# Reordering the sync queue's weight loads and leaving out waits that other waits imply, in a sandwich of a Mamba-2 mixer and six attention layers

## The chip, the cores and the metric

The kernel runs on one Trainium2 chip, on all 8 of its cores. Each core computes one sequence of the batch of 8 and loads its own copy of the weights; the cores don't exchange anything. The metric is the device time of the slowest core, in microseconds (us).

A core has five engines with a queue of instructions each: TensorE (PE, with its weight loads listed apart as PEld), VectorE (DVE), ScalarE (ACT), GpSimd (POOL) and SyncE (SP). SP computes nothing here: it issues the DMA transfers, which 16 DMA engines carry out. An engine's instructions run in the order in which they are written, and engines are held together by semaphores only: `then_inc` raises one, `wait_ge` holds the engine until it has reached a value.

## What is computed

```python
x = x + _layernorm(_L0_attn_ref(_layernorm(x), ...))     # Mamba-2 mixer, model width 128, 256 tokens per core
x = x + _layernorm(_L0_ffn_ref(_layernorm(x), ...))      # the six layers below

for i in range(DEPTH):                                   # DEPTH = 6
    x = attn_layer(shift_tokens(x), Wqkv[i], q_scale[i], k_scale[i], Wo[i]) + x
    x = ffn_layer(shift_tokens(x), ln_g[i], ln_b[i], W1[i], b1[i], W2[i], b2[i]) + x
```

`attn_layer` projects to q, k and v (16 heads of 64), normalises and rotates q and k, attends within windows of 32 tokens (own window and the one before) and projects back to 128. `ffn_layer` is a layer norm and a gated linear unit with a GELU, 341 wide. Everything is float32.

## The kernel before

**Units.** The mixer runs first (it takes about the first 27 us). The layers work on *units*: one layer and one tile of 128 tokens, so 12 units, n = 0 to 11, layer n // 2, tile n % 2. Each engine has a loop over *bodies*; body n holds the start of unit n, the middle of unit n - 1 and the end (output projection and FFN) of unit n - 2. The order within a body is written out by hand for each engine. So three units overlap, and a unit takes its turn about every 18 us.

**One unit's attention.** The q and k projections come in four chunks of 512 columns (L970 to L980), each squared by ACT (`squares`, L1239), rotated by DVE (`rotate`, L1407), summed per head (`head_sums`, L1414), finished by POOL (L883, L906) and transposed by PE (`transpose4`, L1017). PE computes the scores (`score`, L1048), DVE subtracts the maximum (L1440), ACT takes the exponential, PE transposes the result (`transpose_p`), ACT copies it out (`evac_p`, L1291), and PE multiplies with v (`attend`, L1077, in two groups of heads, g = 0 and 1). The end of the second group raises `pv_mm[1]`. DVE normalises (L1446, L1453), PE transposes (`transpose_o`) and applies the output projection (`out_proj`, L1100), which raises `f_mm` by its step F_OUT.

**The value copies.** `attend` reads v in windows that straddle two halves of the tile, so v is needed at other partitions than those at which it is computed. ACT writes v in two halves, b = 0 and 1 (`evac_v`, L1267), and after each half SP issues `value_copies(n, b)` (L762 to L771): three or four SBUF-to-SBUF transfers of 65 to 130 KB (`v_even`, `v_moved`). `attend(n, 0)` waits until all copies of both halves have landed (`copied`).

**Weights.** Five weight buffers hold two layers each, by the layer's parity: the q and k weights `wraw` (four pieces of 256 KB), `wv` (two of 256 KB), `wo` (two of 256 KB), `w1` (two of 170.5 KB) and `w2` (one of 192 KB). Pieces of a later layer go over the buffer of a layer that is done; each `..._piece` function first waits for the last reader. From layer 1 on the q, k and v weights are split in a high and a low part by ACT (`split_high`, L1214, and `split_v_high`, L1233) and POOL (L868, L877). `split_high` waits for all four pieces of its layer, `split_v_high` for both; in ACT's order `split_high(n, 0)` stands before `evac_p(n - 1, 0)`, and `split_v_high(n)` before `evac_v(n, 0)`.

**SP's order** sets when pieces start, and it is what the change rewrites: after the mixer's and the first layers' loads come the value copies of the 12 units, in order, with the pieces between them. All transfers of SP share one queue. L167, L172, L177, L183 and L187 are the issues of `wraw`, `wv`, `wo`, `w1` and `w2`.

**Waits.** An instruction carries one semaphore wait itself; further waits on it are short instructions of the same engine ahead of it (in the chain of waits they show as the engine's name with a q, as in DVEq L1413).

## Time and profile before

| | |
|---|---|
| time, median of 2 runs | 266.58 us (266.01 to 267.15) |
| the profiled execution's own time | 269.59 us |
| its span, slowest core (core 0) | 267.7 us |
| spans of the 8 cores | 261.1 to 267.7 us |
| busy: PE / DVE / ACT / POOL | 91% / 75% / 72% / 60% |
| issued by SP for the layers | 66 weight pieces (2581 KB a layer), 84 value copies |
| mean granted TensorE clock, core 0 | 0.993 of full |

The profile is of one execution, and its rows are of core 0 unless another core is named. Busy shares are means over the whole span; PE's is long because matrix multiplications overlap each other in the record. The time is the span of the slowest core and about 1.9 us around it. "Idle before, releaser" is the time that an engine stood idle ahead of an instruction, and what ended it. The chain of waits follows the work that ended last back to its start: it names the releaser that came last, even where another was only a little earlier.

### The profile page before, as it was taken

How to read it: one execution, taken by the hardware profiler on the slowest of the kernel's cores; microseconds unless marked ns; L12 is line 12 of the kernel's file. 1: busy time of each engine (PE TensorE's matmuls, PEld its weight loads, DVE VectorE, ACT ScalarE, POOL GpSimd, SP SyncE). 2: the span in 40 equal slices, each digit the busy share in tenths (PEclk: the TensorE clock that was granted, in tenths of full speed). 3: DMA queues.
4: the chain of work that ended last, by engine and by line, in shares of the span. 5: the costliest groups of instructions: out<-in, count | busy, mean ns of one | idle time of the engine just before them, and what ended most of it. 6: DMA issues, size and time to landing. Idle time of an engine off the chain costs nothing.

```text
span 267.7 us, 10503 instructions; the slowest of 8 cores (261.1 to 267.7 us)
## 1 busy us (share of the span) xinstructions
PE 242.4 (91%) x4306; PEld 183.0 (68%) x4309; DVE 200.4 (75%) x398; ACT 193.5 (72%) x402; POOL 160.4 (60%) x181
## 2 busy tenths in 40 slices
PE   6997885998889999899999999899999999899784
PEld 2764352676767877777777878767778787678553
DVE  2799844677867978868879779788698797896433
ACT  3594644397679789597896997986968868759454
POOL 5600695182994885768848948766688649157000
PEclk9999999799999999999999999999999999999999
DMA  6998047048165263283451551730313402202100
GB/s 122 217 273 253 10 96 182 7 117 196 47 154 142 49 185 82 47 190 86 153 140 52 139 145 46 178 82 4 93 40 116 132 12 63 62 2 61 44 12 10
DMA packets 17263, 27.06 MB, mean 101 GB/s; under 512 B 2752, under 2 KB 6720, under 8 KB 17216
## 3 DMA queue, kind: packets, MB, share of 16 engines
q1 hardware_dynamic: 17072, 26.33, 39.0%
q8 instruction: 34, 0.56, 1.0%
q14 instruction: 13, 0.11, 0.1%
q10 hardware_dynamic: 144, 0.07, 0.1%
HBM read 17.47 MB, written 0.13 MB: 66 GB/s over the span
## 4 chain that ended last, share of the span: by engine, by line
PE 39%; DVE 14%; DMA 12%; ACT 11%; issue 9%; POOL 8%; SPq 5%; POOLq 1%; DVEq 0%; ACTq 0%
PE psum L1017 8%; DMA v_moved<-v_tile 7%; PE psum L1077 7%; PE psum L1100 4%; POOL qk L906 4%; PE psum L1048 3%; ACT L192 3%; DVE ss L1414 3%; DMA wraw<-in_w_qk 2%; ACT gl L1330 2%; PE psum L976 2%; DVE qk L1407 2%; PE psum L1154 2%; PE psum L980 2%; PE psum L977 2%
## 5 line engine op out<-in xcount | busy, mean ns | idle before, releaser
L883 POOL TENSOR_TENSOR qk<-qk 128x512 f32<-128x512 f32 x48 | 61.1, 1281 | 17.9 <-DVE qk L1407 17.9
L1407 DVE TENSOR_TENSOR qk<-psum,tab 128x1024 f32<-128x1024 f32 x48 | 58.5, 1220 | 3.2 <-ACT sqr L1239 1.8
L868 POOL TENSOR_TENSOR wl<-wraw,wh 128x512 fp32r<-128x512 f32 x20 | 25.3, 1286 | 47.8 <-ACT wh L1214 47.8
L906 POOL TENSOR_TENSOR qk<-qk,rn 128x512 f32<-128x512 f32 x48 | 49.1, 1045 | 7.3 <-ACT rn L1254 7.3
L192 ACT ACT_TABLE_LOAD x29 | 37.2, 1283 | 1.7 <-PEq L1646 1.2
L1017 PE MATMUL psum<-first,qk 128*128 128x128 f32 x192 | 30.3, 282 | 3.9 <-POOL qk L906 1.6
L1414 DVE TENSOR_REDUCE ss<-sqr 128x8 f32<-128x512 f32 x48 | 31.5, 676 | 0.0
L1239 ACT ACTIVATE sqr<-psum 128x512 f32<-128x512 f32 x48 | 28.4, 592 | 2.7 <-PE psum L973 1.6
L1077 PEld LDWEIGHTS psum<-v_even,pT 64*32 64x32 f32 x768 | 16.6, 107 | 18.8 <-DMA v_moved<-v_tile 8.8
L1017 PEld LDWEIGHTS psum<-first,qk 128*128 128x128 f32 x192 | 20.9, 140 | 12.6 <-POOL qk L906 11.9
L1299 ACT COPY oT<-psum 128x512 f32<-128x512 f32 x24 | 14.1, 587 | 20.4 <-PE psum L1017 19.9
L1077 PE MATMUL psum<-v_even,pT 64*32 64x65 f32 x768 | 20.7, 227 | 7.2 <-DMA v_moved<-v_tile 4.7
L1432 DVE TENSOR_REDUCE mx<-psum 128x8 f32<-128x512 f32 x24 | 16.6, 692 | 10.4 <-PE psum L1048 10.1
L1291 ACT COPY pT<-psum 128x512 f32<-128x512 f32 x24 | 14.1, 587 | 14.0 <-PE psum L1017 13.8
L1100 PE MATMUL psum<-oT,wo 128*128 128x128 f32 x192 | 24.0, 278 | 0.0
L1100 PEld LDWEIGHTS psum<-oT,wo 128*128 128x128 f32 x192 | 22.9, 191 | 0.0
L1077 PE MATMUL psum<-v_moved,pT 64*32 64x65 f32 x384 | 20.6, 228 | 0.9 <-issue 0.9
L1048 PE MATMUL psum<-kT,qT 64*32 64x64 f32 x1536 | 20.6, 224 | 0.6 <-DVE qT L1426 0.6
L1077 PE MATMUL psum<-v_tile,pT 64*32 64x65 f32 x384 | 21.1, 229 | 0.0
L1048 PEld LDWEIGHTS psum<-kT,qT 64*32 64x32 f32 x1536 | 16.8, 105 | 5.7 <-issue 4.8
L1125 PE MATMUL psum<-fx,w 128*128 128x129 f32 (+1 forms) x144 | 19.2, 283 | 0.3 <-DVE fx L1484 0.3
L976 PE MATMUL psum<-wh,xh 128*128 128x512 f32 x40 | 18.4, 460 | 0.1
(178 smaller groups left out, 558.1 us busy)
## 6 DMA issues: line engine op xcount, KB each, us to landing
wraw<-in_w_qk SPq DMA_DIRECT2D x24, 256.0 KB, 5.4
v_even<-v_tile SPq DMA_DIRECT2D x24, 130.0 KB, 2.3
v_moved<-v_tile SPq DMA_DIRECT2D x24, 130.0 KB, 3.3
wv<-in_w_v SPq DMA_DIRECT2D x12, 256.0 KB, 5.2
wo<-in_w_o SPq DMA_DIRECT2D x12, 256.0 KB, 3.5
v_even<-v_tile SPq DMA_DIRECT2D x36, 65.0 KB, 3.0
w<-in_w SPq DMA_DIRECT2D x12, 170.5 KB, 3.8
w<-in_w SPq DMA_DIRECT2D x6, 192.0 KB, 3.2
```

The lines of the kernel that those rows point to most:

```text
L192: act.add_instruction(mybir.InstLoadActFuncSet(name=nc.get_next_instruction_name(), act_func_set_id=table_set, ins=[], outs=[]))
L868: nc.gpsimd.tensor_tensor(wl[:, layer % 2, qk_columns(k)], wraw[:, layer % 2, qk_columns(k)], wh[:, layer % 2, qk_columns(k)].bitcast(F32) ...
L883: nc.gpsimd.tensor_tensor(c, c, s[:, :, ::-1, :], ALU.add).then_inc(rope_added[k], 1)
L906: nc.gpsimd.tensor_tensor(h, h, w, ALU.mult).then_inc(qk_done[k], 1)
L976: nc.tensor.matmul(dst, xh[:, n % 2, :], w_hi, start=True, stop=False)
L1017: mm = nc.tensor.transpose(tr_bank[b][:, m * P:(m + 1) * P], blocks(m), ident[:, :])
L1048: mm = nc.tensor.matmul(score_bank[b][32 * j:32 * j + 32, 256 * g + 64 * m:256 * g + 64 * m + 64], qT[rows, t, 4 * g + m, WIN * j:WIN * j ...
L1077: mm = nc.tensor.matmul(score_bank[b][32 * j:32 * j + 32, m * VW:(m + 1) * VW], pT[rows, 4 * g + m, WIN * j:WIN * j + WIN], v, start=True, ...
L1100: mm = nc.tensor.matmul(f_bank[:, 0:P], wo[:, layer % 2, k, :], oT[:, k, :], start=(k == 0), stop=(k == PAIRS - 1), skip_group_check=True)
L1239: nc.scalar.activation(sqr[:, k, :], proj_bank[PJ["qk", n, k][0]], ACT.Square).then_inc(squared[k], 1)
L1407: nc.vector.tensor_tensor(qk[:, k, :, :].rearrange("p w (h d) -> p w h d", d=DH), src, table, ALU.mult).then_inc(roped[k], 1)
L1414: nc.vector.tensor_reduce(ss[:, 8 * k:8 * k + 8], sqr[:, k, :].rearrange("p (h d) -> p h d", d=DH), AX.X, ALU.add).then_inc(summed[k], 1)
```

## The change

It does two things.

1. SP's order. Layer 1's `wo`, `w1` and `w2` pieces are issued with the mixer's loads, behind layer 1's `wv`. In the layers, no piece is issued between the second half's value copies of a unit and the end of its `attend` (`pv_mm[1]`). Pieces go out right behind that point, behind F_OUT, or (one `wv` piece) between the two halves' copies. The waits for `qk_tr` and `proj_mm[3]` that timed pieces are gone.
2. Waits. In TensorE's, ACT's and DVE's programs, waits are left out that hold already whenever another wait of the same engine holds. The instructions and their order on those engines stay.

The diff, cut to its core (the waits that are left out of `transpose_o`, `out_proj`, `ffn_linear`, `stage_high`, `split_high`, `evac_v`, `evac_p`, `evac_o`, `subtract`, `normalise` and `hidden` are of the same kind as those shown):

```diff
@@ mixer_sync
         for half in range(2):
             load_v(sync, wts, loaded, w_v, 1, half)
+        for half in range(2):
+            load_o(sync, wts, loaded, w_o, 1, half)
+        for half in range(2):
+            load_w1(sync, wts, loaded, w_1, 1, half)
+        load_w2(sync, wts, loaded, w_2, 1)
@@ layers_sync
-        sync.wait_ge(proj_mm[3], 1)
         value_copies(0, 0)
-        sync.wait_ge(qk_tr[0], 1)
-        o_piece(1, 0)
-        o_piece(1, 1)
         value_copies(0, 1)
-        sync.wait_ge(qk_tr[3], 1)
-        w1_piece(1, 0)
-        w1_piece(1, 1)
-        w2_piece(1)
-        sync.wait_ge(f_mm, F_OUT)
-        raw_piece(2, 0)
-        raw_piece(2, 1)
+        sync.wait_ge(pv_mm[1], 1)
+        for k in range(4):
+            raw_piece(2, k)
         value_copies(1, 0)
-        sync.wait_ge(qk_tr[0], 2)
-        raw_piece(2, 2)
-        raw_piece(2, 3)
         value_copies(1, 1)
-        v_piece(2, 0)
-        v_piece(2, 1)
         for layer in range(1, DEPTH):
             n = 2 * layer
             sync.wait_ge(pv_mm[1], n)
+            if layer == 1:
+                v_piece(2, 0)
+                v_piece(2, 1)
             raw_piece(layer + 2, 0)
+            raw_piece(layer + 2, 1)
             sync.wait_ge(f_mm, N_F * (n - 1) + F_OUT)
-            raw_piece(layer + 2, 1)
-            raw_piece(layer + 2, 2)
+            if layer > 1:
+                raw_piece(layer + 2, 2)
+            o_piece(layer + 1, 0)
             value_copies(n, 0)
-            sync.wait_ge(qk_tr[0], n + 1)
             v_piece(layer + 2, 0)
             value_copies(n, 1)
-            sync.wait_ge(qk_tr[3], n + 1)
-            v_piece(layer + 2, 1)
             n = 2 * layer + 1
             sync.wait_ge(pv_mm[1], n)
-            o_piece(layer + 1, 0)
-            sync.wait_ge(f_mm, N_F * (n - 1) + F_OUT)
-            o_piece(layer + 1, 1)
+            if layer == 1:
+                raw_piece(3, 2)
             raw_piece(layer + 2, 3)
-            value_copies(n, 0)
-            sync.wait_ge(qk_tr[0], n + 1)
             w1_piece(layer + 1, 0)
             w1_piece(layer + 1, 1)
+            sync.wait_ge(f_mm, N_F * (n - 1) + F_OUT)
+            w2_piece(layer + 1)
+            o_piece(layer + 1, 1)
+            value_copies(n, 0)
+            v_piece(layer + 2, 1)
             value_copies(n, 1)
-            sync.wait_ge(qk_tr[3], n + 1)
-            w2_piece(layer + 1)
@@ TensorE
         def transpose4(use, blocks):
-            b, last = TR[use]
-            if last:
-                pe.wait_ge(tr_free[last[0]][last[2]], last[1] + 1)
+            b = TR[use][0]
...
             if g:
                 pe.wait_ge(shifted_down[0], 2 * n + 2)
-            elif n:
-                pe.wait_ge(normalised[1], 2 * n)
@@ ACT
         def squares(n, k):
             act.wait_ge(proj_mm[k], n + 1)
-            if n:
-                act.wait_ge(summed[k], n)
...
         def evac_qk(n, k):
             act.wait_ge(qk_tr[k], n + 1)
-            if n >= 2:
-                act.wait_ge(sc_mm[g], n - 1)
@@ DVE
         def rotate(n, k):
             dve.wait_ge(squared[k], n + 1)
-            if n:
-                dve.wait_ge(qk_tr[k], n)
...
         def head_sums(n, k):
-            dve.wait_ge(squared[k], n + 1)
-            if n:
-                dve.wait_ge(rn_steps[k // 2], 2 * n)
```

**Place 1: SP behind the first half's copies of unit 0** (before, from the two pieces that stand between the halves; L767 to L771 before and L772 to L776 now are the copies). Before:

```order
L177 DMA wo<-in_w_o 128x512 [waits qk_tr0]
L177 DMA wo<-in_w_o 128x512
L767 DMA v_even<-v_tile 64x520 [waits v_evac1]
L768 DMA v_even<-v_tile 32x520
L769 DMA v_moved<-v_tile 64x520
L771 DMA v_even<-v_tile 32x520
L183 DMA w<-in_w 128x341 [waits qk_tr3]
L183 DMA w<-in_w 128x341
L187 DMA w<-in_w 128x384
L167 DMA wraw<-in_w_qk 128x512 [waits proj_mm0,f_mm]
L167 DMA wraw<-in_w_qk 128x512 [waits proj_mm1]
```

Now:

```order
L772 DMA v_even<-v_tile 64x520 [waits v_evac1]
L773 DMA v_even<-v_tile 32x520
L774 DMA v_moved<-v_tile 64x520
L776 DMA v_even<-v_tile 32x520
L167 DMA wraw<-in_w_qk 128x512 [waits proj_mm0,pv_mm1]
L167 DMA wraw<-in_w_qk 128x512 [waits proj_mm1]
L167 DMA wraw<-in_w_qk 128x512 [waits proj_mm2]
L167 DMA wraw<-in_w_qk 128x512 [waits proj_mm3]
```

Two `wo` pieces ahead of the second copies and three `w` pieces behind them have moved to the loads of the mixer; layer 2's four `wraw` pieces now go out together at the end of unit 0's attention.

**Place 2: SP around the second half's copies of unit 1 and the `wv` pieces of layer 2.** Before:

```order
L167 DMA wraw<-in_w_qk 128x512 [waits proj_mm2,qk_tr0]
L167 DMA wraw<-in_w_qk 128x512 [waits proj_mm3]
L767 DMA v_even<-v_tile 64x520 [waits pv_mm1,v_evac1]
L768 DMA v_even<-v_tile 32x520
L769 DMA v_moved<-v_tile 64x520
L172 DMA wv<-in_w_v 128x512 [waits v_mm0]
L172 DMA wv<-in_w_v 128x512 [waits v_mm1]
L167 DMA wraw<-in_w_qk 128x512 [waits split_done0,pv_mm1]
```

Now:

```order
L772 DMA v_even<-v_tile 64x520 [waits pv_mm1,v_evac1]
L773 DMA v_even<-v_tile 32x520
L774 DMA v_moved<-v_tile 64x520
L172 DMA wv<-in_w_v 128x512 [waits v_mm0,pv_mm1]
L172 DMA wv<-in_w_v 128x512 [waits v_mm1]
L167 DMA wraw<-in_w_qk 128x512 [waits split_done0]
```

The `wv` pieces now wait for the end of unit 1's attention, which before only the `wraw` piece behind them did.

**Place 3: SP at an odd unit of a middle layer (unit 3), from the end of unit 2's attention on.** Before:

```order
L177 DMA wo<-in_w_o 128x512 [waits f_mm,pv_mm1]
L177 DMA wo<-in_w_o 128x512 [waits f_mm]
L167 DMA wraw<-in_w_qk 128x512 [waits split_done3]
L767 DMA v_even<-v_tile 64x520 [waits pv_mm1,v_evac0]
L768 DMA v_even<-v_tile 32x520
L769 DMA v_moved<-v_tile 64x520
L183 DMA w<-in_w 128x341 [waits f_mm,qk_tr0]
L183 DMA w<-in_w 128x341 [waits f_mm]
L767 DMA v_even<-v_tile 64x520 [waits pv_mm1,v_evac1]
L768 DMA v_even<-v_tile 32x520
L769 DMA v_moved<-v_tile 64x520
L187 DMA w<-in_w 128x384 [waits f_mm,qk_tr3]
```

Now:

```order
L167 DMA wraw<-in_w_qk 128x512 [waits split_done2,pv_mm1]
L167 DMA wraw<-in_w_qk 128x512 [waits split_done3]
L183 DMA w<-in_w 128x341 [waits f_mm] x2
L187 DMA w<-in_w 128x384 [waits f_mm]
L177 DMA wo<-in_w_o 128x512 [waits f_mm]
L772 DMA v_even<-v_tile 64x520 [waits pv_mm1,v_evac0]
L773 DMA v_even<-v_tile 32x520
L774 DMA v_moved<-v_tile 64x520
L172 DMA wv<-in_w_v 128x512 [waits v_split_done]
L772 DMA v_even<-v_tile 64x520 [waits pv_mm1,v_evac1]
L773 DMA v_even<-v_tile 32x520
L774 DMA v_moved<-v_tile 64x520
```

Between the two halves' copies one `wv` piece stands where two `w1` pieces stood, and behind the second copies nothing follows where `w2` did.

## Rows read from the trace of the kernel before

**Rows 1.** The page: the chain's shares by line.
```profile
PE psum L1017 8%; DMA v_moved<-v_tile 7%; PE psum L1077 7%; PE psum L1100 4%; POOL qk L906 4%; PE psum L1048 3%; ACT L192 3%; DVE ss L1414 3%; DMA wraw<-in_w_qk 2%; ACT gl L1330 2%; PE psum L976 2%; DVE qk L1407 2%; PE psum L1154 2%; PE psum L980 2%; PE psum L977 2%
```

**Rows 2.** Spans and granted clock by core.
```profile
core 7: 265.8 us, clock 1.000
```

**Rows 3.** Chain in order of time: start us, us, what.
```profile
40.51 6.75 DMA v_moved<-v_tile
...
59.48 6.54 DMA wraw<-in_w_qk
```

**Rows 4.** PE's waits (total, times, longest); timeline, `attend` of unit 0, cores 0, 7.
```profile
PE psum L1077 <- DMA v_moved<-v_tile: 4.7, 5, 3.0
...
47.31 0.25 PE L1077 MATMUL psum<-v_even,pT 64*32 64x65 f32 x2 [2.97 <-DMA v_moved<-v_tile]
...
46.01 0.25 PE L1077 MATMUL psum<-v_even,pT 64*32 64x65 f32 x2 [1.57 <-DMA v_moved<-v_tile]
```

**Rows 5.** Timeline in unit 0: the second half of v (ACT), then SP.
```profile
37.33 0.59 ACT L1267 COPY v_tile<-psum 128x512 f32<-128x512 f32 x1 [0.29 <-PE psum L1004]
...
37.49 1.81 SPq L177 DMA_DIRECT2D wo<-in_w_o  x2
...
39.88 0.59 SPq L768 DMA_DIRECT2D v_even<-v_tile  x1
```

**Rows 6.** A stretch of core 0 (third last: PEclk); `out_proj`, core 0; `attend`, `out_proj`, core 1.
```profile
48.80:52.20 3.40, 3.40 (x70) 1.82 (x69) 2.19 (x4) 1.09 (x2) 1.27 (x1) 0.50 0.00 0
...
53.54 2.00 PE L1100 MATMUL psum<-oT,wo 128*128 128x128 f32 x16
...
45.09 0.25 PE L1077 MATMUL psum<-v_even,pT 64*32 64x65 f32 x2 [0.94 <-DMA v_moved<-v_tile]
...
49.91 2.00 PE L1100 MATMUL psum<-oT,wo 128*128 128x128 f32 x16
```

**Rows 7.** Unit 1: ACT's wait, `attend`; PEld's waits of units 0, 1, core 7.
```profile
ACT wh L1214 <- DMA wraw<-in_w_qk: 1.0, 1, 1.0
...
67.77 0.25 PE L1077 MATMUL psum<-v_even,pT 64*32 64x65 f32 x2 [0.80 <-DMA v_moved<-v_tile]
...
PEld psum L1077 <- DMA v_moved<-v_tile: 2.8, 2, 2.4
```

**Rows 8.** Unit 2: SP, ACT; DMA issues by window, last number median us to landing.
```profile
71.11 4.37 SPq L167 DMA_DIRECT2D wraw<-in_w_qk  x3
...
75.31 0.61 ACT L1233 CAST vh<-wv 128x512 fp32r<-128x512 f32 x1
...
77.02 0.28 ACT L1304 ACTIVATE fq<-psum 128x128 f32<-128x128 f32 x1 [0.62 <-PE psum L1109]
...
wv<-in_w_v SPq DMA_DIRECT2D x2, 256.0 KB, 3.9
...
v_moved<-v_tile SPq DMA_DIRECT2D x1, 130.0 KB, 2.3
```

**Rows 9.** Chain pieces of waits and at transposes, and the page's row of `head_sums`.
```profile
145.02 0.02 DVEq L1413
145.04 0.08 issue
...
104.54 0.83 PE psum L1077 x50
105.37 0.59 PE psum L1017 x4
...
L1414 DVE TENSOR_REDUCE ss<-sqr 128x8 f32<-128x512 f32 x48 | 31.5, 676 | 0.0
```

**Rows 10.** Chain in unit 7's second `attend`, and the page's instruction queue.
```profile
180.27 0.90 issue
...
q8 instruction: 34, 0.56, 1.0%
```

**Rows 11.** The page: DMA busy tenths in 40 slices of 6.7 us.
```profile
DMA  6998047048165263283451551730313402202100
```

More of the change, by code:

```diff
@@ L735, in build_layers @@
     TR, PJ = turns(BODY_TRANSPOSES), turns(BODY_PROJECTIONS)
-    tr_free = {"qk": qk_evac, "p": p_evac, "o": o_evac}
     pj_free = {"qk": roped, "v": v_evac}
@@ L1084, in transpose_o @@
         def transpose_o(n, g):
-            pe.wait_ge(normalised[g], 2 * n + 2)
+            if g:
+                pe.wait_ge(normalised[g], 2 * n + 2)
             transpose4(("o", n, g), lambda m: o[:, 4 * g + m, :, :].rearrange("p b d -> p (b d)")).then_inc(o_tr[g], 1)
@@ L1095, in out_proj @@
                     pe.wait_ge(h_done, n)
-                elif n:
-                    pe.wait_ge(state_ready, n)
             pe.wait_ge(o_evac[g], n + 1)
@@ L1138, in ffn_linear @@
         def ffn_linear(n):
-            if n:
-                pe.wait_ge(h_done, n)
             ffn_in(n, a_bank, 0).then_inc(f_mm, 1)
@@ L1210, in split_high @@
                 act.wait_ge(loaded["wraw"][layer % 2], 64 * (layer // 2 + 1))
-                if layer >= 3:
-                    act.wait_ge(proj_mm[k], 2 * (layer - 2) + 2)
                 nc.scalar.copy(wh[:, layer % 2, qk_columns(k)], wraw[:, layer % 2, qk_columns(k)]).then_inc(split_hi[k], 1)
@@ L1220, in stage_high @@
             act.wait_ge(state_ready, n - 1)
-            act.wait_ge(proj_mm[LAST_CHUNK], n - 1)
-            act.wait_ge(v_mm[1], n - 1)
             nc.scalar.copy(xh[:, n % 2, :], shifted(2 * (n // 2), n % 2)).then_inc(x_hi, 1)
@@ L1248, in inverse_norms @@
             act.wait_ge(floored[g], n + 1)
-            if n:
-                act.wait_ge(qk_done[2 * g], n)
-                act.wait_ge(qk_done[2 * g + 1], n)
             nc.scalar.activation(rn[:, r], ss[:, r], ACT.Ln).then_inc(rn_steps[g], 1)
@@ L1261, in evac_v @@
                 act.wait_ge(zeroed, ZEROED)
-            if n:
-                act.wait_ge(pv_mm[1], n)
             if t:
@@ L1288, in evac_p @@
             act.wait_ge(p_tr[g], n + 1)
-            if n:
-                act.wait_ge(pv_mm[g], n)
             nc.scalar.copy(pT[:, 4 * g:4 * g + 4, :], tr_bank[TR["p", n, g][0]].rearrange("p (k s) -> p k s", k=4))\
@@ L1296, in evac_o @@
             act.wait_ge(o_tr[g], n + 1)
-            if n:
-                act.wait_ge(f_mm, N_F * (n - 1) + F_OUT)
             nc.scalar.copy(oT[:, 4 * g:4 * g + 4, :], tr_bank[TR["o", n, g][0]].rearrange("p (k s) -> p k s", k=4)).then_inc(o_evac[g], 1)
@@ L1326, in gelu @@
             act.wait_ge(f_mm, N_F * n + F_GATES)
-            act.wait_ge(bias_done[0], n // 2 + 1)
+            if n % 2 == 0:
+                act.wait_ge(bias_done[0], n // 2 + 1)
             for c in range(HC):
@@ L1402, in rotate @@
             dve.wait_ge(squared[k], n + 1)
-            if n:
-                dve.wait_ge(qk_tr[k], n)
             src = proj_bank[PJ["qk", n, k][0]].rearrange("p (h d) -> p h d", d=DH).unsqueeze(1).broadcast_to([P, 2, 8, DH])
@@ L1410, in head_sums @@
         def head_sums(n, k):
-            dve.wait_ge(squared[k], n + 1)
-            if n:
-                dve.wait_ge(rn_steps[k // 2], 2 * n)
             nc.vector.tensor_reduce(ss[:, 8 * k:8 * k + 8], sqr[:, k, :].rearrange("p (h d) -> p h d", d=DH), AX.X,
@@ L1420, in evac_qk @@
             dve.wait_ge(qk_tr[k], n + 1)
-            if n >= 2:
-                dve.wait_ge(sc_mm[g], n - 1)
             src = tr_bank[TR["qk", n, k][0]].rearrange("p (m s) -> p m s", m=4)
@@ L1436, in subtract @@
             dve.wait_ge(shifted_down[g], 2 * n + 1)
-            if n >= 2:
-                dve.wait_ge(p_tr[g], n - 1)
             largest = mx[:, g, :].rearrange("p (b m) -> p b m", b=2).unsqueeze(3).broadcast_to([P, 2, 4, 2 * WIN])
@@ L1450, in normalise @@
             dve.wait_ge(normalised[g], 2 * n + 1)
-            if n:
-                dve.wait_ge(o_tr[g], n)
             nc.vector.tensor_tensor(o[:, 4 * g:4 * g + 4, :, :].rearrange("p m b d -> p b m d"), attended[:, :, :, 0:DH],
@@ L1489, in hidden @@
             dve.wait_ge(f_mm, N_F * n + F_LINEAR)
-            dve.wait_ge(bias_done[1], n // 2 + 1)
+            if n % 2 == 0:
+                dve.wait_ge(bias_done[1], n // 2 + 1)
             dve.wait_ge(f_act, N_ACT * n + A_GELU)
```

## Prediction

> **What bounds the kernel now.** I first read the chain of waits by line [rows 1]. No engine holds it: PE lines alternate with DVE, POOL and ACT ones, as one unit's dependent steps take turns with three units' PE work. One entry stands out, the value copies with 7% of the span, some 20 us. That share is not to be had. The chain names whoever came last, and a copy that lands 0.1 us behind `evac_p` enters with its whole flight. What the copies cost is read where PE stood idle for them: 4.7 us in five places on core 0, 2.97 of it ahead of unit 0's first `attend` [rows 4]. The time is the slowest core's, so I kept a second one beside core 0 (267.7 us): core 7 with 265.8 us [rows 2]. Two flights are long, the copies of unit 0 and the `wraw` pieces of layer 2 [rows 3]; both lie in units 0 and 1. From there I went to unit 0's `attend` on several cores: idle 2.97 us on core 0, 1.57 on core 7 [rows 4], 0.94 on core 1 [rows 6]. So the same wait is anywhere from 1 to 3 us.
>
> **Part 1: SP's order, unit 0.** ACT has the second half of v ready at 37.92 us, but SP is at two `wo` pieces from 37.49 to 39.30, and the `w1` and `w2` pieces follow right behind the copies [rows 5]. The `v_moved` copy issued at 40.51 lands at 47.26 [rows 3]. With nothing between, the four issues start at 37.95, at 0.59 us each [rows 5] the last goes at about 39.8, and with a flight of 2.3 us, that of a copy without pieces around it [rows 8], all is there at 42.1. PE's own work lasts to 47.31 - 2.97 = 44.34, so 2.2 us of cover remain and the wait is gone: **-2.97 us on core 0, -1.57 on core 7**. Were that cover gone, the copies would come last again by their lateness, no worse than now. A later start of `attend` carries over whole: `out_proj` follows 4.83 us behind `attend` on core 1 too, where the wait was 0.94 [rows 6].
>
> Core 0 pays a second time. After the idle stretch its granted clock is 0.50, the level of 1.2 GHz, from 48.8 to 52.2 us, and from `attend` to `out_proj` it takes 53.54 - 47.31 = 6.23 us, where core 1 at the full 2.4 GHz takes 49.91 - 45.09 = 4.82 [rows 4, 6]. PE stood idle 0.94 us there and kept its clock. **-1.41 us on core 0**, nothing on core 7, whose clock was full throughout [rows 2].
>
> **Unit 1.** Layer 2's third and fourth `wraw` pieces went out between the two halves' copies, and the last landed at 66.02 [rows 3]. ACT stood idle 1.0 us for them, and as `split_high` stands ahead of `evac_p`, `attend` came late; PE was idle 0.80 us before it [rows 7]. Now all four go out at the end of unit 0's attention, some 11 us earlier than they are needed. **-0.8 us on core 0**; on core 7 PE's weight loads waited 2.8 us for copies in two places, 2.4 of it in unit 0 [rows 7], which leaves 0.4 for unit 1: **-0.3**.
>
> **The `wv` pieces of layer 2, the one new wait.** They went out right behind unit 1's copies and now wait for the end of its attention, where SP issued `wraw` at 71.11 [rows 8]. ACT's `split_v_high` starts at 75.31 and needs both. The second piece is issued at about 71.6. At the 3.9 us of the pair in the trace it lands at 75.5; ACT has 0.62 us idle before its next wait ends at 77.02 [rows 8], so nothing is lost. At the 6.54 us of a `wraw` flight behind a full queue [rows 3] it lands at 78.1, and 78.1 - 75.31 - 0.62 = 2.2 us are lost. These pieces stand first in an empty queue, two more behind them, so I am near the low end: **+0.4 us, bounds 0 and 2.2**. Queued behind the ACT instruction are `evac_v`, then the norm's square and the k transposes' copies, for which PE waits. The Trainium skill (DMA: Bandwidth & Descriptors, Anatomy of one DMA) has a transfer cost about 2 us plus its bytes at 436 GB/s; by it the pair would be there 3.2 us after the issue, and the term were 0. The trace's 3.9 us is longer than that.
>
> **The five pieces that moved into the mixer's loads**, 1045 KB, go out behind all others. The DMA engines are 80% busy up to 26.8 us and idle in the slice to 33.5 [rows 11]; the first half's four copies end at 37.49, so they start at 35. Cost nothing, and nothing on SP, which is through by then.
>
> **Middle layers.** Even units have the same `wv` piece between the copies as before, and one `wo` piece (256 KB) more ahead of the first half's copies, which are not the last to land. Odd units have 256 instead of 341 KB between the halves, and `w2` (192 KB) no longer behind them. SP's issues ahead of the first copies stay three or four, done within the time from F_OUT to `evac_v`. The rest of PE's idle time for copies is 4.7 - 2.97 - 0.80 = 0.9 us in three places [rows 4, 7]. Only some have pieces near them, so I take **-0.3 us on core 0**, none on core 7; bounds 0 and -0.9.
>
> **Part 2: the waits.** Per unit some 12 go from PE, 18 from ACT and 16 from DVE, over 500 in all. One takes 0.02 us on the chain, with 0.08 us behind it [rows 9]. From above: three of the kind stand on the chain in a unit, 0.3 us, or 3.6 us over 12 units. From below: nothing. I take **nothing**, because of what covers them. `head_sums` has two of the waits ahead of it and not a tenth of a us of idle time over 48 instructions [rows 9]: its wait records run while DVE is still at the instruction before. PE's transposes, with the wait that goes, follow `attend` without a gap, at 105.37 behind 104.54 + 0.83 [rows 9]. The late semaphore sits on the instruction itself, and the extra ones are held long before. If an engine were never behind its queue that cover would be gone, and each would cost its 0.1 us. The Trainium skill (Perfetto Trace Analysis, Identifying Dependency Chains) notes that instructions with several waits may get separate semaphore instructions ahead of them; this trace has them, and fewer of them would be time only where they are not covered.
>
> **The sum.** Core 0: -2.97 - 1.41 - 0.8 - 0.3 + 0.4 = -5.1 us, 262.6. Core 7: -1.57 - 0.3 + 0.4 = -1.5 us, 264.3. The slowest core changes, and the span falls from 267.7 to 264.3, **-3.4 us**; the profiled execution's time from 269.59 to about 266.2. The median of the runs is 3.0 us below that execution, so part of core 0's bad luck may be missing there; but some core always has a wait of 1.5 to 3 us in unit 0. I carry the -3.4 over: 266.58 - 3.4 = **263.2 us**.
>
> **The rivals.**
> - *The gain is hidden.* Unit 0 and 1 start sooner on all cores, but the slowest core's time is set by something else, such as gaps in PE's stream: 0.90 us in unit 7's `attend`, with no releaser [rows 10]. Core 1 had only 0.94 us to win. Against it, core 0 and 7 both lead by what they lost early. 266 us. Chance 0.12.
> - *Fetch gaps end, or the waits count.* PE's instructions come through a DMA queue of their own, 34 blocks in all [rows 10]. Weight pieces no longer land during `attend`, which uses them up fastest, and there are fewer instructions. Two such gaps (-1.8), or half of the waits' bound (-1.8), on top of the sum: 261.4, both 259.6. Chance 0.14.
> - *Slower.* The pieces now go out in bursts of three to five at the end of `attend`, where PE goes on through its stream at full pace. If a burst held up a block of instructions in each of the ten units with pieces as in unit 7 [rows 10], that is 10 x 0.90 = 9 us: 266.6 - 3.4 + 9 = 272 us. It decides from 0.35 us a unit on (no gain left), and from 0.9 us it is over 2%. The trace has one or two such gaps in 12 units. Chance 0.04. The Trainium skill (Runtime: NRT & Kernel Launch, Instruction fetch mechanics) calls the cost of crossing a 16 KiB block mostly hidden; by that this rival costs nothing, though the 0.90 us gap is there.
> - *The `wv` pieces come late* by their upper bound, 2.2 instead of 0.4: 265.0 us. Chance 0.05.
>
> My forecast has the remaining 0.65, with its own range of 261.5 to 265.0.
>
> **How the numbers follow.** A measurement of this kernel can tell about 2% from no change, here 5.3 us, so the faster side begins at 261.25. The second rival lies across that line and the forecast's low edge touches it: 0.13 faster. Slower by over 2% needs most of the third: 0.03. Within 2%: 0.84. The range leaves out half of the second rival and the slower one: 260.6 to 266.4 us.
>
> **What would show it.** Right: in the new profile PE has no idle time for `v_moved` before unit 0's `attend`, which starts near 44.3 us; no core's clock falls there; ACT does not wait for `wraw` in unit 1; at most 0.7 us of ACT idle time for `wv` in unit 2; the lines' mean times and the zero idle time of `head_sums` stay. Wrong: an `attend` of unit 0 that still waits for the copies, ACT idle for `wv` by over a microsecond, PE gaps without releaser in more than two units, or units 3 to 9 shorter by more than 0.2 us each, which would be the waits.

## The result, and the profile after

| | before | after |
|---|---|---|
| time, median of runs on the same chip | 267.77 us (34 runs, 266.01 to 282.39) | 266.63 us (35 runs, 264.75 to 269.6) |
| ratio after / before | | 0.9958, 95% interval 0.9939 to 0.9977 |
| the profiled execution's own time | 269.59 us | 266.63 us |
| its slowest core | core 0, 267.7 us | core 5, 264.6 us |
| instructions | 10503 | 10073 |

(The ratio leaves out a disturbed run of 282 us.) The changed kernel is faster by 1.1 us, 0.4%, which is within 2%. I had said 3.4 us less; the range's top was 266.4 us. The 266.58 us from which my sum started was the median of two runs; over 34 runs it is 267.77, so 1.2 us of the distance between 263.2 and 266.63 was in the base and 2.3 us in the size of the change.

The spans and granted clocks of the new profile, three of eight cores (before, core 7 had 265.8 us at clock 1.000, [rows 2]):

```profile
core 0: 263.2 us, clock 0.994
core 5: 264.6 us, clock 0.994
core 7: 263.3 us, clock 0.987
```

First `attend` of unit 0 and first `out_proj` behind it, from the timelines of cores 0, 1 and 5, and `attend` alone on core 7. They answer to [rows 4, 6]:

```profile
46.88 0.25 PE L1069 MATMUL psum<-v_even,pT 64*32 64x65 f32 x2
51.70 2.00 PE L1093 MATMUL psum<-oT,wo 128*128 128x128 f32 x16
...
44.41 0.25 PE L1069 MATMUL psum<-v_even,pT 64*32 64x65 f32 x2
49.23 2.00 PE L1093 MATMUL psum<-oT,wo 128*128 128x128 f32 x16
...
48.62 0.25 PE L1069 MATMUL psum<-v_even,pT 64*32 64x65 f32 x2
53.45 1.77 PE L1093 MATMUL psum<-oT,wo 128*128 128x128 f32 x14
...
46.41 0.25 PE L1069 MATMUL psum<-v_even,pT 64*32 64x65 f32 x2
```

The bracket with the idle time is gone: no core waits there for `v_moved`, and `out_proj` follows after 4.82 or 4.83 us on each. Yet only core 1 starts near 44.3 us. Core 0 won 0.4 us (47.31 to 46.88), core 7 lost 0.4 (46.01 to 46.41), and core 5 starts at 48.62. What they wait for is 18 us earlier. ACT's first `wh` cast of layer 1 on cores 0, 1 and 5, then two pieces of core 5's chain of waits (start, us, what), and PE's wait on core 5:

```profile
28.97 0.62 ACT L1204 CAST wh<-wraw 128x512 fp32r<-128x512 f32 x1 [3.19 <-DMA wraw<-in_w_qk]
...
27.15 0.62 ACT L1204 CAST wh<-wraw 128x512 fp32r<-128x512 f32 x1 [1.21 <-DMA wraw<-in_w_qk]
...
30.69 0.62 ACT L1204 CAST wh<-wraw 128x512 fp32r<-128x512 f32 x1 [4.04 <-DMA wraw<-in_w_qk]
```

```profile
18.49 12.18 DMA wraw<-in_w_qk
...
30.69 0.62 ACT wh L1204
```

```profile
PE psum L968 <- DVE qk L1387: 4.5, 1, 4.5
```

This cast serves layer 1, but stands in ACT's order ahead of unit 0's first square. While ACT waits for the layer-1 weights, unit 0's chain (square, rotate, the next projection) stands still, and PE is idle for 4.5 us. `attend` starts 17.3 us behind the cast on core 1 (44.41 - 27.15), and 17.9 on cores 0 and 5, where PE came back at a lower clock. Core 0 by stretches (the third figure from the end is PEclk, the granted clock):

```profile
31.20:35.00 3.80, 3.41 (x5) 1.48 (x6) 3.32 (x5) 1.45 (x4) 2.81 (x4) 0.55 0.06 21
48.80:52.20 3.40, 3.40 (x80) 2.46 (x80) 3.30 (x7) 2.05 (x5) 1.81 (x2) 1.00 0.25 57
```

The stretch from 48.8 us, at half clock before [rows 6], is at full clock. On core 0 the stretch near half clock (0.55, mostly at the level of 1.2 GHz) has moved to 31 us, behind the new idle time, and the way from the cast to `attend` is 0.6 us longer than on core 1. The second wait of the prediction did go: core 0's next `attend` follows after 18.24 us instead of 20.47, 2.2 us less, as the forecast 1.41 + 0.8.

The new wait for layer 2's `wv`, on ACT, cores 5 and 7, and PE's `attend` of units 1 and 2 on core 7:

```profile
75.04 0.62 ACT L1222 CAST vh<-wv 128x512 fp32r<-128x512 f32 x1 [0.75 <-DMA wv<-in_w_v]
...
73.45 0.62 ACT L1222 CAST vh<-wv 128x512 fp32r<-128x512 f32 x1 [1.38 <-DMA wv<-in_w_v]
```

```profile
64.66 0.25 PE L1069 MATMUL psum<-v_even,pT 64*32 64x65 f32 x2
...
83.81 0.25 PE L1069 MATMUL psum<-v_even,pT 64*32 64x65 f32 x2
```

These two starts are 19.15 us apart on core 7, 18.5 on core 5. So 1.38 us of ACT's idle time cost about 0.65 us of the unit, and 0.75 us cost nothing. Other cores and profiles fit one rule: 1.00 and 1.09 us idle (the change again) gave 18.78 and 18.87, 2.01 us (casts late) gave 19.78, each time the idle time less 0.7 us, close to the slack of 0.62 us in the prediction. Last, `head_sums` and the instruction queue from the page, which are as in [rows 9, 10]:

```profile
L1392 DVE TENSOR_REDUCE ss<-sqr 128x8 f32<-128x512 f32 x48 | 31.4, 675 | 0.0
...
q8 instruction: 34, 0.56, 0.9%
```

**Where the time went, in one table.** From the first `attend` of a unit on each core I took two figures, as mean over the eight cores of one profiled execution: the start of unit 0, with the latest core in brackets, and the distance from unit 0's to unit 11's start. The rest of the span is 17.2 to 17.5 us in all of them. Each row is one execution: two profiles of the kernel before differ by 0.8 us in the second column, so a smaller difference there proves little by itself. The kernels are those of the experiments below; a ratio is to the kernel before on the same chip, with its interval.

| kernel | unit 0, us | units 0 to 11, us | ratio |
|---|---|---|---|
| before | 46.0 (47.6) | 200.8 | 1 |
| before, second profile | 45.4 (47.3) | 200.0 | 1 |
| the change | 46.0 (48.6) | 199.1 | 0.9958 (0.9939 to 0.9977) |
| the change, again | 44.4 (46.6) | 199.0 | 0.9937 (0.9902 to 0.9971) |
| order alone | 44.7 (46.6) | 200.8 | 0.9976 (0.9948 to 1.0005) |
| five pieces alone | 44.8 (46.2) | 200.5 | 0.9977 (0.9942 to 1.0011) |
| all waits out alone | 45.3 (46.8) | 199.9 | 0.9973 (0.9944 to 1.0001) |
| PE's waits out alone | 45.7 (47.0) | 199.6 | 1.0009 (0.9977 to 1.0041) |
| ACT's, DVE's out alone | 45.1 (48.3) | 200.5 | 1.0033 (1.0004 to 1.0062) |
| gated | 44.4 (45.3) | 199.2 | 0.9902 (0.9865 to 0.9939) |
| gated, again | 44.1 (44.6) | 199.1 | 0.9941 (0.9907 to 0.9976) |
| casts late | 44.0 (44.2) | 199.7 | 0.9904 (0.9871 to 0.9936) |
| gated, casts late | 44.1 (44.4) | 200.2 | 0.9897 (0.9852 to 0.9942) |
| all waits tripled | 45.7 (48.5) | 203.8 | 1.0093 (1.006 to 1.0127) |
| PE's tripled | 46.4 (48.6) | 202.3 | 1.0035 (1.0007 to 1.0064) |
| ACT's tripled | 45.8 (46.9) | 201.2 | 1.0013 (0.9984 to 1.0042) |
| DVE's tripled | 46.6 (48.7) | 200.9 | 1.0015 (0.9985 to 1.0045) |
| the change, PE padded | 44.7 (46.6) | 200.5 | 0.9987 (0.9957 to 1.0017) |

### The profile page after: what moved, and what is told of

Its sections match the earlier page's. It is cut to its first block, busy times and chain, and to the rows that moved or that the text cites. A ratio compares the mean times of both kernels' runs of the same rounds, so it can differ in the third digit from the quotient of the medians.

```text
span 264.6 us, 10073 instructions; the slowest of 8 cores (260.7 to 264.6 us)
## 1 busy us (share of the span) xinstructions
PE 243.7 (92%) x4309; PEld 183.2 (69%) x4309; DVE 199.2 (75%) x398; ACT 194.0 (73%) x402; POOL 160.4 (61%) x181
## 4 chain that ended last, share of the span: by engine, by line
PE 44%; ACT 12%; DVE 12%; DMA 10%; POOL 7%; SPq 7%; issue 5%; POOLq 1%; DVEq 0%; ACTq 0%
PE psum L1010 9%; PE psum L1069 6%; PE psum L1093 5%; DMA wraw<-in_w_qk 5%; POOL qk L901 4%; PE psum L1040 4%; DVE qk L1387 3%; PE psum L1146 3%; DVE hd L1470 3%; ACT gl L1311 3%; POOL qk L878 3%; PE psum L971 3%; DMA v_moved<-v_tile 3%; ACT L192 2%; PE psum L975 2%
## 5 line engine op out<-in xcount | busy, mean ns | idle before, releaser
L1227 ACT ACTIVATE sqr<-psum 128x512 f32<-128x512 f32 x48 | 28.4, 592 | 3.1 <-PE psum L968 2.0
L1279 ACT COPY oT<-psum 128x512 f32<-128x512 f32 x24 | 14.1, 587 | 17.2 <-PE psum L1010 16.7
L1251 ACT COPY v_tile<-psum 128x512 f32<-128x512 f32 x24 | 14.0, 584 | 6.0 <-PE psum L1004 3.9
```

Source lines behind the costliest of these rows:

```text
L1227: nc.scalar.activation(sqr[:, k, :], proj_bank[PJ["qk", n, k][0]], ACT.Square).then_inc(squared[k], 1)
```

## The experiments

### The two parts apart, and the five pieces

**order_only**: SP's program of the changed kernel, all waits kept. **waits_only**: the waits left out, SP's program of before. **five_only**: the kernel before with only this:

```diff
@@ mixer_sync, behind layer 1's wv
+        (the wo, w1 and w2 pieces of layer 1)
@@ layers_sync
         value_copies(0, 0)
-        sync.wait_ge(qk_tr[0], 1)
-        o_piece(1, 0)
-        o_piece(1, 1)
         value_copies(0, 1)
-        sync.wait_ge(qk_tr[3], 1)
-        w1_piece(1, 0)
-        w1_piece(1, 1)
-        w2_piece(1)
```

**gated**: the changed kernel with one wait more.

```diff
@@ mixer_sync
             load_v(sync, wts, loaded, w_v, 1, half)
+        sync.wait_ge(loaded["wraw"][1], 64)
         for half in range(2):
             load_o(sync, wts, loaded, w_o, 1, half)
```

> The change's order of SP alone; every wait of TensorE, ACT and DVE stays. Theory (the waits are worth nothing): within 0.4 us of the changed kernel, so about 1.1 us below the kernel before, with ACT idle for layer 1's wraw pieces ahead of its first weight split by 1 to 4 us and no PE idle time for v_moved in unit 0. Rival (the waits carry the gain): no faster than before, or slower by up to 1 us.

> SP's order of before, the waits left out. Theory (covered waits): ratio to before 1.000, at most 0.5 us either way; PE idle for v_moved in unit 0 as before (1 to 3 us), units of the same length. Rival (the waits carry the gain, some 0.1 us for each of a few a unit): 1 us or more faster, spread evenly over units 1 to 11.

> The kernel before, with one edit: layer 1's two wo, two w1 and one w2 piece are issued with the mixer's loads, as in the change. Theory: it holds both effects of the change's start, the copies of unit 0 no longer waited for (-1.5 to -3 us) and ACT held for wraw (+1 to +2.5 us), so 0 to 1 us faster than before. Rival (the loads in the mixer cost nothing): 2 to 3 us faster than before.

> The changed kernel, but SP waits until layer 1's four wraw pieces have landed before it issues the five pieces that the change put behind the mixer's loads. Theory (those five slow the wraw pieces, for which ACT waits ahead of unit 0's first squares): wraw lands near 27 us on all cores as before, ACT's idle time for it falls from 1.2 to 4.0 us to under 1 us, unit 0's attend starts near 44.3 to 45.2 us, and the time is 1.5 to 2.5 us below the changed kernel's, 0.985 to 0.991 of before. Rival (the late start of the changed kernel is chance of the execution, not of these loads): same as the changed kernel, 0.996 of before, with the same spread of wraw landings.

Measured: 266.24, 265.95, 265.75 and 264.41 us, with 267.17 for the kernel before. Each part alone is 0.9 to 1.4 us faster by the medians, with intervals that just reach 1. The order's gain in the table sits in unit 0, and the five pieces alone have all of it (44.8 us). Unit 1 is shorter too (18.25 us from `attend` to `attend`, 18.8 before), but unit 3 is longer (18.6 instead of 18.2). The waits' gain sits behind unit 0. Holding the five pieces back gave 2.8 us, which spoke for a theory A: the pieces queued behind `wraw` make it late. The next runs weighed it on one chip.

### Is `wraw` late because of the five pieces?

> The changed kernel once more, on the chip and in the rounds of the three others. Theory A (the five pieces queued behind layer 1's wraw make it land late): again wraw's last piece lands at 28 us or later on most cores, unit 0's attend starts at 46 us in the mean over the cores, and the time stays 1 us below the kernel before. Theory B (the late landing in the first profile of it was an execution like any other, since the runs with only the new order and with only the five pieces had 27.0 and 27.3 us): wraw lands at 27.2 in the mean, attend of unit 0 starts near 44.7, and the time is 2 us below the kernel before, the sum of the 0.9 and 1.2 us that the order and the waits gave alone.

> The changed kernel, with SP waiting for all four wraw pieces of layer 1 before it issues the five pieces, beside the changed kernel itself. Theory A: 1.5 to 2.5 us less than the changed kernel in the same rounds, as between the first runs of the two (2.76 against 1.14 below the kernel before). Theory B: the same as the changed kernel within 0.5 us.

Measured: 265.0 and 264.51 us, kernel before 266.57. Theory A is refuted in its size: 0.5 us between the two, with intervals that overlap. The changed kernel's second profile has `wraw` landing at 26.9 us in the mean where the first had 28.4. Over all profiled executions here, the last piece of layer 1's `wraw` lands at 27.25 us without pieces behind it (mean of 72 cores in nine executions) and at 27.38 with them (48 cores in six). The latest core of an execution has 28.7 and 29.0. Its lateness was there before the change. Whether the gate adds some tenths remains open.

### The late weights taken off unit 0

**wh_late**: in the changed kernel, layer 1's two casts of unit 0 stand behind its last square, and POOL's subtraction behind them; **gated_wh_late** has the gate too.

```diff
@@ ACT, body order
                 squares(n - 1, 2)
+                if n == 1:
+                    split_high(0, 0)
+                    split_high(0, 1)
                 split_v_high(n - 1)
...
                 stage_high(n)
-                split_high(n, 0)
+                if n:
+                    split_high(n, 0)
...
             if live(n):
-                split_high(n, 1)
+                if n:
+                    split_high(n, 1)
```

> The changed kernel, with layer 1's first two casts wh<-wraw taken off the place ahead of unit 0's first square on ACT and put behind its last one (and POOL's subtraction with it), so that a late wraw of layer 1 holds nothing of unit 0; SP is as in the changed kernel. If the late wraw is what ate the gain: ACT has no idle time for wraw ahead of unit 0, attend of unit 0 starts at 43.7 to 44.4 us on all cores instead of 44.4 to 48.6, no core's granted clock falls at 31 to 35 us, and the time is 2 us below the changed kernel. If something else set unit 0's start, or the lost time is given back later (the units' sum after unit 0 grows by what is won), the time is within 0.5 us of the changed kernel.

> The changed kernel with both repairs: SP waits for layer 1's wraw before it issues the five pieces, and layer 1's first two casts stand behind unit 0's last square on ACT. If the late wraw is the only thing left in unit 0, the second repair makes the first one idle: attend of unit 0 at 43.7 to 44.3 us on all cores as in the kernel with late casts alone, and the same time as that within 0.4 us (2.2 us below the kernel before). If the five pieces also disturb the first units in another way, it is 0.5 us or more below that one.

`attend` of unit 0 on core 3 and core 7 of wh_late, whose `wraw` landed at 28.9 and 29.1 us, and ACT's first square on core 7:

```profile
43.92 0.25 PE L1071 MATMUL psum<-v_even,pT 64*32 64x65 f32 x2
...
43.97 0.25 PE L1071 MATMUL psum<-v_even,pT 64*32 64x65 f32 x2
```

```profile
27.36 0.60 ACT L1229 ACTIVATE sqr<-psum 128x512 f32<-128x512 f32 x1 [0.84 <-PE psum L970]
```

All eight cores start between 43.8 and 44.2 us, where I had forecast 44.3 for all. The mechanism is shown: with the copies out of the way, the wait for `wraw` is what spreads unit 0. The time fell less than the 2 us expected, to 264.69 us against 265.0 for the change on the same chip, and the two ratios' intervals overlap; the gain in time is not shown. Part of what unit 0 won is given back: from unit 1's `attend` to unit 2's it takes 19.1 us in the mean, 18.6 in the changed kernel. Core 0 waits for `wv` (2.01 us), and five other cores stand idle in unit 2's `score` without a releaser, as core 3 does:

```profile
79.45 0.30 PE L1042 MATMUL psum<-kT,qT 64*32 64x64 f32 x4 [0.81 <-issue]
```

Its unit takes 19.49 us, where core 5, without such a stretch, has 18.51. The part on PE's blocks below comes back to them. With the gate as well, 265.6 us against 268.45 for the kernel before, the ratio is the same within its interval. These kernels and the gated one have the lowest ratios, 0.6 to 1.0% below the kernel before, though the changed kernel itself had 0.6% on the second chip.

### Do the waits cost anything?

**waits_x3** writes each wait that the change leaves out three times in the kernel before (578 instructions more: 150 on PE, 228 on ACT, 200 on DVE). **x3_pe**, **x3_act** and **x3_dve** do so for one engine.

```diff
@@ DVE, head_sums, as an example
                 dve.wait_ge(rn_steps[k // 2], 2 * n)
+                dve.wait_ge(rn_steps[k // 2], 2 * n)
+                dve.wait_ge(rn_steps[k // 2], 2 * n)
```

> The kernel before with each wait that the change leaves out written three times, some 430 waits become 1290; they hold already whenever the first of them holds. My prediction (they cost nothing, as they run while the engine is behind its queue): the time of the kernel before within 0.4 us, and the same 200.8 us from unit 0's attend to unit 11's. The rival (each costs a little on the chain; the three kernels without them have 199.2 to 199.8 us there, the three with them 200.5 to 200.8): twice the removed waits are added, so twice the gain of 1.2 us is lost, 202.5 to 203.5 us there and a time 2 to 2.5 us above the kernel before.

> The kernel before with only TensorE's left-out waits written three times (about 150 more wait instructions; the trace of the kernel with all three engines' waits tripled has 150 more on PE, 228 on ACT, 200 on DVE). That kernel took 3.0 us more from unit 0's attend to unit 11's (mean over the cores, 200.8 to 203.8) and 2.9 us more time than the kernel before. Theory A (each wait costs where its engine has just caught up with its queue, so all three engines share in it by number): 0.8 us more on that stretch, time 0.5 to 1 us above before. Theory B (PE's waits carry nothing, since PE has the most work queued; DVE and ACT pay): 200.8 there within 0.4, the time of before.

> The kernel before with only ACT's left-out waits written three times (about 228 more wait instructions). Theory A (shared by number): 1.2 us more from unit 0's attend to unit 11's, time 1.2 us above before. Theory B (DVE and ACT alone pay, half each): 1.5 us more. Rival: ACT's waits are hidden, as ACT runs ahead: 200.8 within 0.4.

> The kernel before with only DVE's left-out waits written three times (about 200 more wait instructions, two of them ahead of each head_sums, which showed no idle time and carried my argument that waits cost nothing). Theory A (shared by number): 1.0 us more from unit 0's attend to unit 11's, time 1 us above before. Theory B (DVE pays most, as its chain from reduce to subtract and reciprocal to multiply is followed directly by PE): 1.5 to 2.5 us more. My prediction's argument: 200.8 within 0.4 and the time of before.

Measured: 269.59 us (kernel before 266.57), then 269.17, 268.39 and 268.71 (268.45). The first came out as its rival had it (203.8 us, 3.0 us more time), and refutes my "nothing" for all waits together. For ACT and DVE alone it holds within the intervals. PE's alone cost 1.4 us behind unit 0, and unevenly: the unit periods of x3_pe are 19.5 us at unit 1, 19.0 at unit 5 and 18.75 at unit 11, where the kernel before has 18.8, 18.2 and 17.8; units 4 and 8 are 0.5 and 0.7 us shorter than before (periods are means over the cores, `attend` to `attend`, named by the unit that they end at). A price per wait would be spread evenly. But PE's alone don't explain the first run either: with the same PE program, **waits_x3** has 203.8 us and x3_pe 202.3, most of the difference in units 2, 4 and 9, and ratios of 1.0093 and 1.0035. ACT's and DVE's waits cost some 1.5 us on top of PE's, and 0.4 and 0.0 us when tripled by themselves. That stays open.

PE's idle stretches without a releaser told more. [rows 10] had one; here are core 0 of the kernel before in units 3 and 7, and core 0 of x3_pe in unit 4:

```profile
108.13 0.21 PE L1077 MATMUL psum<-v_even,pT 64*32 64x65 f32 x1 [0.57 <-issue]
181.17 0.21 PE L1077 MATMUL psum<-v_moved,pT 64*32 64x65 f32 x1 [0.90 <-issue]
```

```profile
123.47 0.24 PE L1081 MATMUL psum<-v_even,pT 64*32 64x65 f32 x1 [0.71 <-issue]
```

I numbered PE's records of each trace in order. All 162 such stretches of over 0.25 us inside `attend`, in 14 traces of eight cores, stand at a number that leaves 184 (178 to 192) when divided by 256: 3000 and 5816 in the kernel before, 3768 and 8120 in x3_pe, 2232 in the kernels without PE's waits. PE's program is some 8800 instructions long, and the instruction queue moves 34 blocks. Of such places, those that fall 240 to 260 instructions behind a unit's first `attend` instruction, the end of the second group, had a gap of over 0.15 us in 97% of cases (56 of 58, 0.56 us in the mean); of those at 200 to 240 a third had one (94 of 280), and of those in the first 120 none in over 600. Leaving out PE's waits moves the places. That is a theory F to set against a price per wait, W.

The lengths of the units bear it out core by core. In the kernel before, unit 8 takes 17.72 or 17.73 us on the three cores without a gap in unit 7's `attend`. On the five with one, of 0.60, 0.63, 0.65, 0.90 and 0.94 us, it takes 18.60, 18.64, 18.65, 18.91 and 18.93. So such a stop costs its length and 0.27 us more.

### Where PE's blocks end

**pe_waits_only** and **actdve_waits_only** leave the waits out on PE, or on ACT and DVE, of the kernel before. **after_pad32** adds waits that hold already to the changed kernel, ahead of everything:

```diff
@@ mixer_tensor
         keep_busy(bank[7], 10)
+        for _ in range(32):
+            pe.wait_ge(setup, 1)
         pe.wait_ge(first_dma, 16)
```

> The changed kernel with 32 waits that hold already put at the very start of PE's program, where PE waits for the first DMA. Theory F (PE's gaps stand at every 256th instruction of PE and are long only where that falls into the last 60 of attend's instructions): the places move by 32 instructions, so the gap of 0.6 us in unit 2's attend (at 84 to 87 us, six cores of eight) is gone, and gaps of 0.4 to 0.9 us appear in the attend of units 3, 7 and 11 on most cores, none of which had one; from unit 0's attend to unit 11's 199.0 becomes 199.6 to 200.3 us, with unit 3's period up by 0.5 and unit 2's down by 0.5; time 0.3 to 1.3 us above the changed kernel. Theory W (each wait costs its share where it stands): waits ahead of the first DMA cost nothing, units and gaps stay where they are, 199.0.

> The kernel before with only PE's waits left out (99 of PE's instructions). Theory F: all of the gain from the waits, 199.4 to 200.0 us from unit 0's attend to unit 11's (before 200.8), with the gaps of units 3, 7 and 8 gone and one in unit 2. Theory W: a quarter of it by number, 200.5.

> The kernel before with only ACT's and DVE's waits left out (178 and 140 instructions), PE's instructions as before. Theory F: PE's gaps in units 3, 7 and 8 as before, 200.5 to 200.9 us from unit 0's attend to unit 11's, and the time of the kernel before within 0.4 us; my prediction's step (nothing) holds for these engines. Theory W: three quarters of the gain by number, 199.8.

> The kernel before once more, for a second profile of it. If the first one was an execution with bad luck in unit 0: the slowest core has a span of 264 to 266 us instead of 267.7, and PE's idle time for v_moved ahead of unit 0's attend is under 2 us on the slowest core. If not: again a core with nearly 3 us there and a span of 267 or more.

With the start of PE's program padded, no gain over the kernel before is measured: 267.05 us against 266.65. The changed kernel was not run on this chip, and on the other two its ratios' intervals overlap with this one, so the loss of the gain is likely but not proven by the times. The profile is clearer. (PE has only 16 instructions more, as two of these waits share one, so the places moved by 16, not 32.) I had named units 3, 7 and 11: the gaps stand at the very end of unit 7's `attend`, and in the transposes right behind the `attend` of unit 3 (seven cores) and unit 11 (four). I had not named unit 10 (three cores), and unit 2's gap stayed on two cores. Unit 7's `attend` now has a gap on all eight cores, which had none in the changed kernel. On core 1:

```profile
175.74 0.24 PE L1071 MATMUL psum<-v_tile,pT 64*32 64x65 f32 x1 [0.72 <-issue]
```

In the changed kernel's second profile, core 0 has such a gap in unit 6, and padded at the same place:

```profile
157.40 0.25 PE L1069 MATMUL psum<-v_even,pT 64*32 64x65 f32 x2 [0.44 <-issue]
```

```profile
157.22 0.25 PE L1071 MATMUL psum<-v_even,pT 64*32 64x65 f32 x2 [0.56 <-issue]
```

That one stayed: its place moved from some 221 instructions behind the unit's start to some 205, still inside the sensitive end. From unit 0 to 11 it takes 200.5 us, 1.5 more than without the padding (199.0). Over these units the stops sum to 1.5 us a core, against 0.55 without the padding; with 0.27 us more for each they come to 2.3 against 0.8 us, which is the whole of the difference. W alone can't be the cause of this: nothing was added in any unit. pe_waits_only has 199.6 us behind unit 0, against 200.8 and 200.0 in the two profiles of the kernel before; actdve_waits_only has 200.5, as F expects. Its time was 0.9 us above the kernel before (ratio 1.0033, interval 1.0004 to 1.0062), where I had expected 0.4 at most; its mean core is level (262.8 us both), its slowest 0.6 us longer. In the time, though, pe_waits_only is level with the kernel before: its mean core is 0.6 us shorter over the runs (262.2 against 262.8), its slowest is not (265.1 against 264.9). So this half of the gain is at the limit of what can be measured in the time.

The second profile of the kernel before, cores 3 and 4, and core 4's `attend` of unit 0:

```profile
core 3: 264.7 us, clock 0.992
core 4: 265.3 us, clock 0.994
```

```profile
46.95 0.25 PE L1077 MATMUL psum<-v_even,pT 64*32 64x65 f32 x2 [2.56 <-DMA v_moved<-v_tile]
```

Its slowest core is 2.4 us shorter than the 267.7 us that my sum started from, but a core with 2.56 us of idle time is there again, where I had expected under 2 us. So the first profile's long span was chance in part, but the wait was not.

## Why the prediction was wrong, point by point

- **Unit 0, the copies: the wait went as forecast.** No core waits for them ahead of `attend`. The half-clock stretch behind it is gone, as is the 1.41 us that it cost core 0. What that won is the next point.
- **Unit 0, "PE's own work lasts to 47.31 - 2.97 = 44.34": the step that failed.** I read it on core 0 and used it for every core. It is 17.3 to 17.6 us from the `wh` cast, and the cast waits for layer 1's `wraw`, which lands anywhere from 23.0 to 30.7 us. In the executions with SP's old order `attend` of unit 0 starts at 45.8 us in the mean and at 47.7 on the latest core (nine executions); with the five pieces moved and the old place of the casts at 44.9 and 46.9 (five executions). The change is worth 0.8 us on the latest core there, not 3; in the first two profiles core 0 won 0.43 us instead of 2.97, and core 7 lost 0.40 instead of winning 1.57. With the casts moved it is 44.2 on the latest core. I had looked at the copies' wait alone, the last of two.
- **Unit 1, `wraw` of layer 2: right.** `attend` follows unit 0's after 18.25 us on all eight cores, 18.8 in the mean before (18.5 in the second profile). But unit 3 became longer, by 0.4 us with the new order alone, so little of it reached the end; a part of that are PE's stops in unit 2's `attend`.
- **The `wv` pieces, +0.4 (0 to 2.2): about right.** ACT was idle 0.2 us on core 0, 0.75 on core 5, 1.38 on core 7. That is over the microsecond that I had named as a sign of error, and it cost core 7 0.65 us; the mean distance from unit 1 to 2 is 18.7 us, as before. The second piece was issued 0.4 us behind the first and took 3.8 to 5.1 us to land, against the 3.9 read.
- **The five pieces, "cost nothing": right** within 0.13 us of `wraw`'s landing. The slice from 26.5 us, idle before [rows 11], now carries them, and on this core 5 also `wraw`'s late pieces (the fifth digit below is 6 where it was 0).

```profile
DMA  6999604062174272371751743721324202202100
```

- **Part 2, waits cost nothing: not refuted for ACT's and DVE's waits that were left out; wrong in its effect by PE.** Leaving out 99 of PE's instructions moved the ends of its blocks. Behind unit 0 the change has 0.9 to 1.8 us less than the kernel before, and the stops, with 0.27 us more for each, fell from 1.6 or 1.9 us a core to 0.8 or 0.9. So they are about half of it or more; the rest is not accounted for. Tripled on top of PE's, ACT's and DVE's waits did cost 1.5 us. The chain's 0.1 us beside a wait was no price.
- **The carrying over of -3.4: wrong too.** It was the difference of the slowest cores, 267.7 to 264.3. That the new profile's slowest has 264.6, and core 0 263.2 for the 262.6 forecast, is luck: on core 0 units 2 to 11 together became 1.9 us shorter, where I had next to nothing, and that made up for most of what unit 0 did not give. On core 7 units 1 to 11 became 3.8 us shorter. In the runs on the second chip the slowest core of the kernel before has a mean span of 264.7 us, 3.0 below that profile; the changed kernel's has 263.2. So the slowest core gained 1.5 us there, not 3.4. I had seen that the profiled execution lay 3.0 us above the median and kept the difference all the same.
- **The rivals.** "The gain is hidden" gave 266 us, 0.6 below its base where 1.1 was measured, and is nearest; its mechanism was half right: gaps in PE's stream go on, and so does another wait. "Fetch gaps end" was seen, but by the shift of the instructions, not by pieces that no longer land in `attend`. The slower one, a block held up per burst, did not come: q8's share fell from 1.0% to 0.9%, and the gaps keep to their places whatever SP does.

Summed up on the mean core by profiles: unit 0 -0.6 to -0.9 us, units 1 to 11 -1.3 (two profiles each: 200.4 to 199.1). Over the runs of the second chip the mean core gained 1.2 us and the slowest 1.5, and 0.2 of it was given back outside the spans (below). The profiles thus show more than the runs, 1.9 to 2.2 us against 1.2, as far apart as two profiles of one kernel can be.

## What to carry to other kernels

Before a wait is priced, look at what would end last without it, on every core: a wait of 1 to 3 us that varies can hide another that varies as much. A weight cast for the next layer should not stand ahead of the present unit's first step. And a gain or loss of a microsecond that comes with a changed number of instructions on TensorE may be only that its blocks now end elsewhere: pad the start of its program by a few instructions and measure again, and count the stops without a releaser in both profiles.

## What the runs showed of the hardware that I had not expected

- PE's stream stops where a 256th instruction falls into the end of a dense run of short instructions (128 loads and 128 multiplications of `attend`) or right behind it. All 292 stretches of 0.15 us or more without a releaser that follow unit 0's first `attend`, in all 18 traces, stand at such a place: 226 in `attend`, 35 in the transposes behind it, 27 in `score`, 4 in the FFN. They last up to 1.6 us, most of them 0.3 to 1.0. Sixteen instructions more at the start of the program cost 1.5 us in the profile. The Trainium skill (Runtime: NRT & Kernel Launch, Instruction fetch mechanics) says that instructions come in blocks of 256 and that crossing one is mostly hidden; the traces agree on both, and show the place where it is not. Why the remainder is 184 is open.
- The time stands 2.1 us above the slowest span in every kernel without ACT's and DVE's waits, and 1.8 to 1.9 us in every other (means over 6 to 35 runs each; PE's waits make no difference, 1.87). It gives back 0.2 us of the gain. The cause is open.
- Layer 1's last `wraw` piece lands over a range of 1.3 to 5.6 us within one execution (23.0 to 28.6 us in waits_only, its issues between 14.4 and 19.1; 27.1 to 30.7 us in the changed kernel's first profile), with or without transfers behind it in the queue.
